# Attention and routed experts on one core: front operands and products in another order, 71 slots, and other gates for the output scatters

### What does this kernel compute?

```python
# x: 4 x 1024 x 256 float32; ctx: 4 x 154 x 256; 16 heads of 16
x = x + xattn(_layernorm(x, axis=-1), ctx, Wq, Wk, Wv, Wp, bp, ln_g, ln_b)
x = x + ffn(_layernorm(x, axis=-1), ...)

# xattn
q = _layernorm(heads(x1 @ Wq.T), ln_g, ln_b) * SCALE
k = _layernorm(heads(x2 @ Wk.T), ln_g, ln_b);  v = heads(x2 @ Wv.T)
out = merge(softmax(q @ k.T) @ v) @ Wp.T + bp

# ffn: 4096 tokens, 8 experts of 192, two experts for each token
scores = sigmoid(x @ W_gate_router)
_, sel = top_k(scores + expert_bias, 2)
w = top_scores / (top_scores.sum(-1) + EPS)
shared = (silu(x @ Wg_s) * (x @ Wu_s)) @ Wd_s
out = shared + sum over the two chosen e of w[e] * ((silu(x @ Wg[e]) * (x @ Wu[e])) @ Wd[e])
```

### Which lines change?

- **SP:** the small operands (`gb`, `own_sb`, `id16`), the centring matrix and the query weights are issued ahead of the key weights and the context; the first 768 KB of `X1` are issued as 512 KB (`x_first`) and 256 KB.
- **POOL:** the two fills come first, ahead of the `xT` loads, and wait for nothing; the second is written as 2048 float32 and not as 4096 float16.
- **PE:** the centring product is ahead of the key product; `project(0)` and `project(1)` follow the key product directly, ahead of the values; three key turns are ahead of `values(3)`; `project(2)` is ahead of the last key turn.
- **DVE:** the query weights are centred and the statistics of four tiles taken ahead of the key squares; the second coefficient's product is taken out of the key chain; the low half of the keys is computed once and copied; `guard` is applied ahead of the `KR` copies.
- **Tile tables:** a token-half test. `half` is where each expert's region stood after the first 2048 tokens. A gate on slot i-1 or i-2 is dropped when slot i holds only tokens of the first half and the earlier slot only tokens of the second, and whenever slot i is unused.
- **Slots:** the last round has three slots (`USED` = 71) instead of four; the padding rows' spare addresses are those of the dropped slot.

```diff
+USED = SLOTS - 1
+def of_four(a, tiles):
+    return min(4, USED - 4 * a) if isinstance(a, int) else 4
...
         def _(sp):
-            for k in range(KC):
-                sp.dma_start(wkv_sb[:, k], wkv[k * P:(k + 1) * P]).then_inc(kv_in, 16)
-            for k in range(KC):
-                sp.dma_start(c_x[:, k, 0:KT * P], ctxT[k * P:(k + 1) * P, 0:KT * P]).then_inc(kx_in, 16)
             for dst, src in ((gb[:, 0, :], ln_g.partition_broadcast(P)), (gb[:, 1, :], ln_b.partition_broadcast(P)),
                              (own_sb[:], own), (id16[:], ident16)):
                 sp.dma_start(dst, src).then_inc(g_in, 16)
             for dst, src in ((cen, centre), (wq_raw, wq)):
                 sp.dma_start(dst, src.rearrange("(k p) n -> p k n", p=P)).then_inc(wq_in, 16)
-            sp.dma_start(X1[:, 0:EARLY * TT, :], x_t[:, 0:EARLY * TT]).then_inc(x_rows[0], 16)
+            for k in range(KC):
+                sp.dma_start(wkv_sb[:, k], wkv[k * P:(k + 1) * P]).then_inc(kv_in, 16)
+            for k in range(KC):
+                sp.dma_start(c_x[:, k, 0:KT * P], ctxT[k * P:(k + 1) * P, 0:KT * P]).then_inc(kx_in, 16)
+            sp.dma_start(X1[:, 0:2 * TT, :], x_t[:, 0:2 * TT]).then_inc(x_first, 16)
+            sp.dma_start(X1[:, 2 * TT:EARLY * TT, :], x_t[:, 2 * TT:EARLY * TT]).then_inc(x_rows[0], 16)
...
         def _(pool):
-            pool.wait_ge(kv_in, 16 * 2)
+            pool.memset(VS[:, :, :, :], 0.0).then_inc(v_zero, 1)
+            pool.memset(scores_in[:, k_words:], 0.0).then_inc(kr_zero, 1)
             for n in range(EARLY):
                 pool.dma_start(early_x[n], ...)
-            pool.wait_ge(w_h, 1)
-            pool.memset(VS[:, :, :, :], 0.0).then_inc(v_zero, 1)
-            pool.memset(KR[:, :, :, :, :], 0.0).then_inc(kr_zero, 1)
...
-            for i in range(SLOTS):
+            for i in range(USED):
                 pool.wait_ge(f_yd["e"], i + 1)
...
             for i in range(len(key_parts)):
                 dve.wait_ge(k_sq, i + 1)
-                dve.tensor_reduce(kss[:, rows], khat[:, rows], AX, ALU.add).then_inc(k_part, 1)
+                dve.tensor_reduce(kss[:, of_part(i)], khat[:, of_part(i)], AX, ALU.add).then_inc(k_part, 1)
...
-                for c, dst in ((0, ktmp), (1, kbias)):
-                    dve.tensor_tensor(dst[:, rows], keys[:, rows], each(gco[:, c, :], ...), ALU.mult).then_inc(k_norm, 1)
+                times(ktmp, 0, i)
+            times(kbias, 1, 0)
...
-            centred_queries()
+            times(kbias, 1, 1)
+            times(kbias, 1, 2)
...
-            low(0)
-            low(1)
-            dve.wait_ge(x_rows[0], 16)
-            stats(0, EARLY * TT)
             spreads(0, 0)
+            dve.wait_ge(k_fin, 1)
+            dve.wait_ge(k_hl, 1)
+            link(dve.tensor_tensor(khl[:, 1, :, :, 0, :], keys_h, khl[:, 0, :, :, 0, :], ALU.subtract))
+            dve.tensor_copy(khl[:, 1, :, :, 1, :], khl[:, 1, :, :, 0, :]).then_inc(k_lo, 1)
...
                 link(dve.tensor_reduce(etf, wide, AX, ALU.add))
+                dve.tensor_tensor(step_h[:, 0:E - 1], half[:, 1:E], half[:, 0:E - 1], ALU.subtract)
+                link(dve.tensor_scalar(step_h[:, E - 1:E], half[:, E - 1:E], -1.0, None, ALU.mult))
+                link(dve.tensor_tensor(wide_h, wide, step_h.unsqueeze(1).to_broadcast([P, SLOTS, E]), ALU.mult))
+                link(dve.tensor_reduce(of_half, wide_h, AX, ALU.add))
+                link(dve.tensor_scalar(of_half, of_half, half[:, 0:1], None, ALU.add))
...
+                link(dve.tensor_tensor(of_half, behind, of_half, ALU.subtract))
+                dve.tensor_scalar(early, of_half, float(-P), None, ALU.is_le)
+                link(dve.tensor_scalar(of_half, of_half, 0.0, None, ALU.is_ge))
+                for k in range(2):
+                    link(dve.scalar_tensor_tensor(out=flags[:, k], in0=etf, scalar=float(E), in1=flags[:, k], op0=ALU.is_lt, op1=ALU.mult))
+                    both, at = wide_h[:, k + 1:, k], flags[:, k, k + 1:]
+                    link(dve.tensor_tensor(both, early[:, k + 1:], of_half[:, 0:SLOTS - 1 - k], ALU.mult))
+                    link(dve.scalar_tensor_tensor(out=at, in0=both, scalar=0.5, in1=at, op0=ALU.is_lt, op1=ALU.mult))
                 link(dve.tensor_tensor(gate, flags, gates_at, ALU.add))
```

More of the change, by code:

```diff
@@ L459, in _ @@
             pool.wait_ge(kr_set, GH)
+            pool.wait_ge(x_first, 16)
             for b in range(3):
@@ L723, in gates @@
                 def gates(a):
-                    for k in range(4):
+                    for k in range(of_four(a, tiles)):
                         act.wait_ge(f_gu[kind], 4 * a + (k + 1))
@@ L814, in turned_bias @@
                 last.then_inc(bias_turned, 1)
+            pe.wait_ge(wq_in, 16 * 2)
+            for mt in range(KC):
+                for k in range(KC):
+                    last = pe.matmul(bankQ[:, mt * D:(mt + 1) * D], cen[:, k, mt * P:(mt + 1) * P], wq_raw[:, k, :],
+                                     start=(k == 0), stop=(k == KC - 1))
+            last.then_inc(wq_c, 1)
             pe.wait_ge(kx_in, 16 * 2)
-            pe.wait_ge(w_h, 1)
+            pe.wait_ge(w_k, 1)
             for t in range(KT):
@@ L823, in _ @@
                     last.then_inc(k_rd, 1)
-            pe.wait_ge(wq_in, 16 * 2)
-            for mt in range(KC):
-                for k in range(KC):
-                    last = pe.matmul(bankQ[:, mt * D:(mt + 1) * D], cen[:, k, mt * P:(mt + 1) * P], wq_raw[:, k, :],
-                                     start=(k == 0), stop=(k == KC - 1))
-            last.then_inc(wq_c, 1)
+            pe.wait_ge(w_h, 1)
+            project(0)
+            project(1)
             values(0)
@@ L833, in _ @@
             values(2)
-            pe.wait_ge(w_h, 2)
-            project(0)
-            project(1)
+            pe.wait_ge(g_in, 16 * 4)
+            for i in range(3):
+                turned_keys(i)
             values(3)
-            pe.wait_ge(g_in, 16 * 4)
-            for i in range(6):
+            for i in range(3, 6):
                 turned_keys(i)
@@ L842, in _ @@
             turned_keys(6)
+            project(2)
             turned_keys(7)
@@ L845, in _ @@
             turned_queries(1)
-            project(2)
             def scores(u):
```

97 lines of the change are left out of this document (57 added, 40 removed).

### What does the profiler show before the change?

The page is one execution under the profiler, slowest core; times in us unless marked ns, Lnnn a source line. Parts: engine busy times, 40 slices in busy tenths (PEclk is TensorE's granted clock), DMA queues, the critical chain, the costliest instruction groups (busy, mean ns, idle before and its releaser), DMA issues.

```text
span 559.3 us, 11096 instructions
## 1 busy us (share of the span) xinstructions
PE 490.4 (88%) x2908; PEld 285.9 (51%) x2909; DVE 342.6 (61%) x1043; ACT 241.4 (43%) x472; POOL 215.4 (39%) x183
## 2 busy tenths in 40 slices
PE   5867799999888979789999983999999999999990
PEld 4653344544434524334555542667666766766760
DVE  5995557667888688656858731455555555555540
ACT  2356878888777776764240110222222222222210
POOL 5001411111011753054235531354655466465544
PEclk9879999999999999999999997999999999999995
DMA  8928601111101311044174663265566457556633
GB/s 260 363 105 306 146 20 39 39 39 47 47 22 38 106 69 58 20 150 138 64 231 166 221 196 123 47 116 95 85 103 115 72 88 123 97 85 103 110 35 47
DMA packets 43767, 60.60 MB, mean 108 GB/s; under 512 B 6512, under 2 KB 34800, under 8 KB 43120
## 3 DMA queue, kind: packets, MB, share of 16 engines
q1 hardware_dynamic: 28688, 36.92, 22.3%
q0 software_dynamic: 15040, 23.21, 21.2%
HBM read 33.77 MB, written 29.52 MB: 113 GB/s over the span
## 4 chain that ended last, share of the span: by engine, by line
PE 51%; DVE 18%; ACT 8%; issue 8%; DMA 7%; POOL 3%; POOLq 1%; SPq 1%; DVEq 0%; ACTq 0%
PE bankS L1052 17%; PE bankS L1068 10%; DMA sorted_rows<-XR,route 5%; PE bankV L891 5%; ACT attn L614 4%; PE bankR L752 3%; POOL sorted_rows L470 3%; PE bankQ L752 2%; PE bankV L895 2%; PE bankD L1041 1%; DVE rec L1286 1%; PE bankQ L1059 1%; DMA out<-VR,attn 1%; PE bankV L1041 1%; PE bankR L1059 1%
## 5 line engine op out<-in xcount | busy, mean ns | idle before, releaser
L525 POOL DMA_INDIRECT out<-VR,attn x72 | 111.2, 1544 | 103.6 <-DVE VR L1509 52.6
L1052 PE MATMUL bankS<-experts,scores_in 128*128 x288 | 105.1, 498 | 2.9 <-issue 2.6
L470 POOL DMA_INDIRECT sorted_rows<-XR,route x64 | 63.3, 988 | 86.1 <-DMA sorted_rows<-XR,route 25.2
L614 ACT ACTIVATE attn<-bankS,bias 128x512 f32<-128x512 f32 x128 | 81.1, 681 | 9.8 <-PE bankS L863 9.7
L1068 PE MATMUL bankS<-experts,scores_in 96*128 x288 | 74.4, 380 | 0.7 <-DVE scores_in L1500 0.7
L728 ACT ACTIVATE scores_in<-bankS 128x192 f32<-128x192 f32 x72 | 23.8, 330 | 111.7 <-PE bankS L1052 111.7
L1052 PEld LDWEIGHTS bankS<-experts,scores_in 128*128 128x128 f32 x288 | 52.6, 193 | 35.1 <-issue 10.9
L891 PE MATMUL bankV<-attn,VS 128*32 128x512 f32 x256 | 61.1, 598 | 5.3 <-DVE OTT L1288 5.3
L893 PE MATMUL bankD<-attn,ON 128*32 128x512 f32 x256 | 61.1, 598 | 0.0
L1494 DVE TENSOR_TENSOR scores_in<-scores_in,bankS 128x192 f32<-128x192 f32 x72 | 25.5, 354 | 53.2 <-ACT scores_in L728 52.5
L443 POOL DMA_DIRECT2D x_in<-in_xT x13 | 9.5, 734 | 118.8 <-PE bankQ L752 116.7
(11 more groups left out here) (254 smaller groups left out, 839.4 us busy)
## 6 DMA issues: line engine op xcount, KB each, us to landing
VS<-sorted_rows SPq DMA_DIRECT2D x72, 130.0 KB, 2.9
x_cols<-X2T SPq DMA_DIRECT2D x16, 256.0 KB, 2.0
out<-X SPq DMA_DIRECT2D x8, 512.0 KB, 4.2
x_in<-in_xT POOLq DMA_DIRECT2D x15, 256.0 KB, 3.9
scores_in<-x_cols SPq DMA_DIRECT2D x14, 256.0 KB, 3.4
experts<-in_wgu SPq DMA_DIRECT2D x2, 1536.0 KB, 11.8
X<-in_x SPq DMA_DIRECT2D x1, 2048.0 KB, 16.1
experts<-in_wd SPq DMA_DIRECT2D x2, 768.0 KB, 18.3
```

The lines of the kernel that those rows point to most:

```text
L470: pool.indirect_dma_start(sorted_rows.rearrange("s p r -> (s p) r"), bass.IndirectOffsetOnAxis(ap=index, axis=0), rows, None, bounds_check ...
L525: pool.indirect_dma_start(out, bass.IndirectOffsetOnAxis(ap=dest[:, i:i + 1], axis=0), y_out[:, i % 4], None, bounds_check=B * N + SPARE - ...
L614: act.activation(Pb[:, u % 2, c, :], bankS[:, c % GH, :], ACT.Exp, bias=bias[:, b, GH * g + c:GH * g + c + 1] if c < GH else biasR[:, b, g ...
L1052: last = pe.matmul(gate_bank(k)[:, 0:2 * F], x_col[:, k, c * P:(c + 1) * P], rhs, start=(c == 0), stop=(c == KC - 1))
```

### What were the times without the change?

| | |
|---|---|
| median of 3 runs | 566.54 us (564.31 to 569.44) |
| the profiled execution | 561.25 us, its span 559.3 us |
| instructions | 11096 |
| PE busy | 490.4 us (88% of the span) |
| DVE, ACT, POOL busy | 342.6, 241.4, 215.4 us |
| mean DMA rate | 108 GB/s |
| chain that ended last | PE 51%, DVE 18%, ACT 8%, issue 8%, DMA 7%, POOL 3% |

### What happened to the run time?

The edit saved 1.5% of the run time.

| | before | after |
|---|---|---|
| median of 4 runs of each, taken together | 565.48 us (564.31 to 569.44) | 557.00 us (554.13 to 560.28) |
| ratio, 95% interval | | 0.9848 (0.9803 to 0.9893) |
| profiled execution, its span | 561.25, 559.3 us | 554.13, 552.0 us |
| mean granted clock in it | 0.967 | 0.975 |

The change takes 8.5 us off the median; by the interval it is 1.1 to 2.0% faster, clear of zero but small. The forecast was 7.8 less, 558.7 us, with 554 to 563.5 as its range. The two profiled executions are the fastest of their kernels in this comparison and 7.1 us apart; that of the kernel before is not one of its four runs.

The account below looks back on a forecast made before the run. The prediction took PE and DVE to carry most of the chain of waits, with DVE bounding the front and POOL the end. Terms 3.2 - 2.2 + 6.8 = 7.8 us less, from 566.54 to 558.7 us; range 554 to 563.5.

Parts of the forecast that it names:

- Front, 3.2 forecast: Start of the kernel up to the second unit's scores: 3.2 us gained, bounds 1 and 5.
- turning behind it at 3 us: Ahead of the first scores: with the projection's 3.73 us hidden, the second piece's turning takes 3 us; scores at 40.3.
- The guard's wait: Front, DVE: the guard, now ahead of the KR copies, waits 1 us for POOL, between 0.2 and 2.2.
- Tile tables, 2.2 forecast: Shared stage: fourteen more DVE instructions delay the stream 2.9 us, 1.1 covered; 2.2 us lost, bounds 0 and 4.
- The 0.4 for a slower last store: End of shared stage: the last store's 512 KB goes out beside the first row loads, 0.4 us more.
- Half gates, 0: Expert slots: the token-half test removes only slot 32's gate on slot 30, which landed long before; no gain.
- Unused gates and the slot, 6.8 forecast: Tail on POOL: dropping unused slots' gates and one slot gains 6.8 us, bounds 5 and 7.
- a wait that lets go with denser steps: Tail: 1.5 us of waiting in the six steps after slot 65 disappears, giving 1.89 us steps.
- Late operands: Rival, front: context lands at 15, not 11.5, front gives nothing; gain 4.6 us, 562 us; chance 0.16.
- the slower case: Rival, row scatters: every landing becomes 5.37 us, stage 15 us longer, kernel 7 us slower, 574 us; chance 0.05.
- the gate was the wait: Tail: opposite of a rival blaming POOL's register loads or accumulating transfers; that rival: tail 3 us, total 562.5; chance 0.09.
- Covered tables: Rival, shared stage: row scatters end later anyhow or the stream catches up; no loss, front 4, 555.7 us; chance 0.16.

Follow-up runs that it names:

- late projection: Changed kernel with the third piece's projection back directly ahead of the first scores; 562.08 us, 0.984 of the kernel before.
- two_groups: Changed kernel without half test, first row loads ahead of the last shared store, two row-scatter groups in flight; 546.02 us, 0.963 of the kernel before.
- front alone: Kernel before with only the changed front; its tables, gates and 72 slots kept; 557.63 us, 0.987 of the kernel before.

### Why was the prediction right, step by step?

- **Front, 3.2 forecast.** The gain is 4.8 us from the second unit on. The landings and the chain up to the first normed queries were about right (context 11.68 for 11.5; `x_first` 14.68 for 13.8; first key sum 16.74 for 15.9; first normed queries 27.40 for 27.6). Too small was the gain behind them: the first scores came at 37.70 and not at 40.3. The term that was mis-sized is the "turning behind it at 3 us" that should come in the place of the projection's 3.73. What PE waited for there was ACT's copy, 1.12 us; the late projection gives 2.4 us for its place, and the forecast had 0.7. The guard's wait was 0.47 us and not 1. The clock had a part that the prediction does not name: PE was granted 0.50 of it from 38 to 42 us in the kernel before and 1.00 from 34 to 38 in the changed one, and the projection's eight products took 3.73 and 1.97 us.
- **What the front's gain is made of.** By experiment 2.2 us are the fills, at both marks. The other 2.6 at the second unit are not the new order of SP's queue, nor centring and statistics ahead of the key sums, since the kernel with both put back (weights first) keeps the gain. What is left is the work that became shorter: by the rows, a copy in place of a second low half (1.49 and 0.50 us for 2.89), statistics of four tiles instead of six (1.41 for 2.06), and two waits of DVE for ACT (0.96 and 0.56) that are gone. ACT's order was also changed, which the description of the change leaves out (the squares of the first two query pieces, and four of the first unit's exponentials ahead of the third piece's root). No run takes these apart.
- **Tile tables, 2.2 forecast.** The stream lost 3.5 us (forecast 2.9). The row loads lost 2.4 of the 3.15 us that were there at 264 us: in the kernel before they followed the last sum by 3.4 us, as the last scatter landed later, and now by 2.35, so 1.05 of the 3.5 was covered (forecast 1.1). The 0.4 for a slower last store did not show. That the block costs the stream its time is shown twice, by taking the test out and by cutting the block.
- **Half gates, 0.** So it is: without the test slot 32 waits as long.
- **Unused gates and the slot, 6.8 forecast.** 5.5 measured, the lower half of the range of 5 to 7. The gate gave 3.4 us at slot 65 and 2.97 at the end, the slot 2.19 (forecast 1.9). The term that was wrong is the 1.5 us of a wait that lets go with denser steps. It did not let go: the steps behind slot 65 take 2.16 us on average in both kernels (12.93 us for six, 10.79 for five). Before, one step of 3.28 us held nearly all of the waiting, 1.74 us for DVE's result of slot 69; now four of the five wait 0.5 to 0.8 us each, mostly for the landing of an earlier scatter.
- **Sum.** 4.8 - 1.65 (clock) - 2.4 + 5.5 = 6.25 and 0.9 more between the row loads and slot 64 make the 7.1 us of the profiled executions. No experiment explains the 0.9; that stretch takes 189.9 to 191.8 us in the thirteen profiled executions, with no visible relation to what was changed. The errors of the terms, one too small and one too large, cancelled: that the total came within 1 us was luck, as the mechanisms were right and two sizes were not.
- **Rivals.** Late operands and the slower case did not come, and the gate was the wait. Covered tables would have needed the scatters to be late. In the changed kernel the last one was 6.9 us earlier; in the kernel without the half test it landed at about the time of the last sum.

### What carries over to other kernels?

Work on an engine with slack is free only in pieces shorter than the time to its next due product: cut a long block before cutting its work. Where two streams meet, a change that frees time in one of them pays only up to the other. Look up how far behind that one is, and shorten it too: here the group waits of the row scatters and one store held PE's transposes back by 6.5 us against the last sum (5.7 behind it, then 0.7 ahead). Where the spread of runs is larger than the effect, read marks, and know the spread of the marks as well.

### What did the runs show that was not expected?

**The run-to-run spread goes with PE's clock.** In one block the runs of the kernel before lie between 560.34 us at a mean granted clock of 0.968 and 569.47 at 0.956, and the slower ones nearly always have the lower clock. Those of two_groups lie between 543.71 at 0.979 and 552.05 at 0.966. Where the time is lost shows in the windows of PE (columns: stretch, its length, busy time, count, granted clock, DMA share, GB/s), first in the kernel without the half test, then in the one before, over the same step of the attention. The third view is the timeline of PE in the kernel without the half test.

```profile
192.00:196.00 4.00, 2.00 (x18) 1.00 0.36 132
...
198.00:200.00 2.00, 2.00 (x12) 0.51 0.05 15
```

```profile
196.00:198.00 2.00, 0.80 (x10) 1.00 0.53 198
...
200.00:202.00 2.00, 2.00 (x19) 1.00 0.22 75
```

```profile
195.78 0.62 PE L904 MATMUL bankV<-attn,VS 128*32 128x512 f32 x2 [2.00 <-DVE OTT L1308]
...
197.64 1.07 PE L904 MATMUL bankV<-attn,VS 128*32 128x512 f32 x2
```

PE stood 2.00 us for DVE; then it was granted 1.2 GHz (0.51 of the clock in the window from 198 us), and products that take 0.60 us at full clock took 1.07. In the kernel before the same idle time (1.99 us) came at 197 us, in the changed kernel (2.00 us) at 192, and in both the clock stayed at 2.4 GHz. What decides this no run here shows.

Such a stretch costs 1.5 to 1.7 us where it falls on work that the rest waits for. From the second unit's scores to the first row scatter it is 134.0 us in the kernel before and in the changed one, and 135.7 in front alone (a stretch at 66 us) and without the half test (one at 54). The changed kernel has one at 46 to 50 us, which cost nothing, and one at 234 (1.65 us: the next scatter 3.16 us earlier instead of 4.8). The profiled executions have none to five of them between 44 and 264 us. So the front's gain is partly paid back in one run and not in another.

**The row scatters did not need to wait for each group**: with twice as many in flight POOL still issued one every 1.28 us.
